# Attention values with full-width stationary blocks and one shared accumulation per pair of heads

## The edit

The values' stationary blocks become 128 columns wide. Head r of a pair has its 33 used columns at 64r, and the rest of its block is zero. The 16 matmuls of a pair then all write the whole bank and add into one accumulation, begun by the first matmul of head 0 and closed by the last of head 1. Before, each head had an accumulation of its own in half of the partitions. The buffer `va` is twice as large; the fills, ScalarE's copy of the high part and GpSimd's subtraction of the low part now come in two pieces, one for each r.

```diff
-        va = part([P, RT, NH, OW], f16)
+        va = part([P, RT, NH // 2, 2, 2 * OW], f16)
...
+        def heads_of(t, r):
+            return t[:, :, :, r, OW * r:OW * r + OW]
+        def vf_of(r):
+            return vf.rearrange("p j (q r) c -> p j q r c", r=2)[:, :, :, r]
...
-                    nc.gpsimd.memset(va.rearrange("p j n c -> p (j n c)").bitcast(f32), 0.0).then_inc(s["pool_chain"], 1)
+                    nc.gpsimd.memset(va.rearrange("p j q r c -> p (j q r c)").bitcast(f32), 0.0).then_inc(s["pool_chain"], 1)
                     pool.wait_ge(s["pool_chain"], 1)
-                    nc.gpsimd.memset(va[:, :, :, 2 * HD:2 * HD + 1], 1.0).then_inc(s["b_heads_set"], 1)
-                    pool.wait_ge(s["b_heads_set"], 1)
+                    for r in range(2):
+                        nc.gpsimd.memset(heads_of(va, r)[..., 2 * HD:2 * HD + 1], 1.0).then_inc(s["b_heads_set"], 1)
+                    pool.wait_ge(s["b_heads_set"], 2)
...
-                            nc.gpsimd.tensor_tensor(va[:, :, :, HD:2 * HD], vf, va[:, :, :, 0:HD], ALU.subtract
-                                                    ).then_inc(s["b_vlo_ready"], 1)
+                            for r in range(2):
+                                nc.gpsimd.tensor_tensor(heads_of(va, r)[..., HD:2 * HD], vf_of(r), heads_of(va, r)[..., 0:HD],
+                                                        ALU.subtract).then_inc(s["b_vlo_ready"], 1)
...
-                    act.wait_ge(s["b_heads_set"], 1)
-                    nc.scalar.copy(va[:, :, :, 0:HD], vf).then_inc(s["b_vhi_ready"], 1)
+                    act.wait_ge(s["b_heads_set"], 2)
+                    for r in range(2):
+                        ins = nc.scalar.copy(heads_of(va, r)[..., 0:HD], vf_of(r))
+                    ins.then_inc(s["b_vhi_ready"], 1)
...
-                                ins = nc.tensor.matmul(bank(6 + p % 2)[OW * r:OW * r + OW, t * MKQ:OWN],
-                                                       va[:, t, n, :], part_[n % PR][:, o:o + w],
-                                                       start=t == 0 and x == 0, stop=t == RT - 1 and x == 1,
+                                ins = nc.tensor.matmul(bank(6 + p % 2)[:, t * MKQ:OWN],
+                                                       va[:, t, p, r, :], part_[n % PR][:, o:o + w],
+                                                       start=r == t == x == 0, stop=r == 1 and t == RT - 1 and x == 1,
```

## What the kernel has to compute

```python
x = x + attn_a(layernorm(x))
x = x + ffn(layernorm(x))
x = x + attn_b(layernorm(x))      # changed here
x = x + ffn(layernorm(x))

# attn_b, x is (B, S, D) = (4, 512, 256)
q, k, v = ...                     # rope on q and k
scores = einsum('bhqd,bhkd->bhqk', q, k) / sqrt(16)
attn = softmax(where(causal, scores, min))
out = einsum('bhqk,bhkd->bhqd', attn, v)
```

## Baseline

| | before |
|---|---|
| measured, median of 3 (lowest, highest) | 292.1 us (284.89, 304.95) |
| profiled execution, its own time | 284.06 us |
| span of the profiled core (all: 277.3 to 282.3) | 282.3 us |
| TensorE matmul busy | 237.8 us (84%) |
| TensorE weight load busy (beside the matmuls) | 168.1 us (60%) |
| VectorE, ScalarE, GpSimd busy | 179.4, 97.3, 40.3 us |
| mean granted clock, 0 to 175 us | 0.91 |
| granted clock, 175 to 195 us | 1.00 |
| granted clock, 195 to 200, 200 to 205, 205 to 210 us | 0.73, 0.50, 0.74 |
| granted clock, 210 to 240 us | 1.00 |

### Profiler output for the unedited kernel

One profiled execution on the slowest core, in us unless ns is written; L12 is line 12 of the kernel. 1 busy time (PEld: TensorE's weight loads), 2 busy tenths in 40 slices (PEclk: granted clock), 3 DMA queues, 4 the chain that ended last, 5 costly groups with the idle time before them and its releaser, 6 DMA issues. The chain is left out here.

```text
span 282.3 us, 4311 instructions; the slowest of 8 cores (277.3 to 282.3 us)
## 1 busy us (share of the span) xinstructions
PE 237.8 (84%) x1653; PEld 168.1 (60%) x1653; DVE 179.4 (64%) x371; ACT 97.3 (34%) x163; POOL 40.3 (14%) x38
## 2 busy tenths in 40 slices
PE   8599996999200899999999968986999976799994
PEld 3289985997100465556665624633667765488883
DVE  3589819982999699987654566687334553223332
ACT  1235100003402345443444201526346682331330
POOL 1310000000500200000000031236234652000000
PEclk9989998999755599999999999999579999689999
DMA  6754940000058600000000000201500000000001
GB/s 136 185 146 138 228 129 2 2 0 0 0 50 83 199 6 0 3 0 0 2 0 0 3 5 0 65 21 54 115 3 0 5 0 2 0 1 2 0 2 37
DMA packets 17257, 11.48 MB, mean 41 GB/s; under 512 B 9554, under 2 KB 14802, under 8 KB 17234
## 3 DMA queue, kind: packets, MB, share of 16 engines
q1 hardware_dynamic: 17236, 11.20, 17.5%
HBM read 9.80 MB, written 1.38 MB: 40 GB/s over the span
## 5 line engine op out<-in xcount | busy, mean ns | idle before, releaser
L933 PE MATMUL banks<-row_memory,w_hi 128*128 128x256 f16 (+1 forms) x264 | 57.3, 329 | 0.0
L254 PE MATMUL banks<-w_hi 128*128 128x512 f16 x92 | 28.7, 460 | 26.0 <-PEq L836 21.0
L1010 DVE TENSOR_TENSOR arena<-arena 128x512 f16<-128x512 f32 x24 | 16.5, 689 | 31.4 <-ACT arena L900 31.4
L933 PEld LDWEIGHTS banks<-row_memory,w_hi 128*128 128x128 f16 x264 | 26.5, 100 | 14.4 <-ACT row_memory L886 0.9
L959 PE MATMUL banks<-w_hi,arena 128*128 128x256 f16 x192 | 35.0, 273 | 0.1
L628 PE MATMUL banks<-arena,con 128*128 128x128 f32 x256 | 31.7, 284 | 2.2 <-DVE arena L422 2.2
L254 PEld LDWEIGHTS banks<-w_hi 128*128 128x128 f16 x92 | 10.1, 114 | 38.5 <-issue 31.9
L628 PEld LDWEIGHTS banks<-arena,con 128*128 128x128 f32 x256 | 30.8, 200 | 2.8 <-DVE arena L422 2.6
L933 PE MATMUL banks<-row_memory,w_lo 128*128 128x256 f16 (+1 forms) x132 | 32.4, 329 | 0.0
L893 ACT ACTIVATE arena<-banks,c_ge 128x512 f32<-128x512 f32 x24 | 16.4, 685 | 45.6 <-PE banks L933 45.6
L1482 DVE TENSOR_REDUCE nmax<-banks 128x1 f32<-128x512 f32 (+1 forms) x32 | 16.3, 552 | 12.0 <-PE banks L1342 12.0
(11 more groups left out here) (162 smaller groups left out, 357.9 us busy)
## 6 DMA issues: line engine op xcount, KB each, us to landing
arena<-in_b_qkv_t SPq DMA_DIRECT2D x1, 1280.0 KB, 7.0
arena<-in_gate_scale_t SPq DMA_DIRECT2D x4, 256.0 KB
arena<-in_up_scale_t SPq DMA_DIRECT2D x4, 256.0 KB
arena<-in_down_scale_t SPq DMA_DIRECT2D x4, 256.0 KB
con<-in_consts SPq DMA_DIRECT2D x1, 529.0 KB, 16.4
row_memory<-in_x SPq DMA_DIRECT2D x4, 128.0 KB, 3.3
row_memory<-in_x_rows SPq DMA_DIRECT2D x1, 512.0 KB, 12.1
scratch<-arena SPq DMA_DIRECT2D x4, 128.0 KB, 5.2
```

The lines of the kernel that those rows point to most:

```text
L254: nc.tensor.matmul(o, w_hi[0][:, F - P:F], w_hi[0][:, F - ROWS:F], start=True, stop=True)
L933: ins = nc.tensor.matmul(o[:, g * rows:(g + 1) * rows][:, cols], w[:, c:c + P], xx[:, kt, cols], start=n == 0, stop=n == 3 * KT - 1)
L1010: nc.vector.tensor_tensor(il[i % R], inter[i % R], ih[i % R], ALU.subtract).then_inc(s["inter_lo_ready"], 1)
```

## Expected

TensorE was taken to set the pace for part of the second attention. Some 1.8 us gained less perhaps 0.2 us for ScalarE's split copy, about 1.6 us net, turned 284.1 into 282.5 us, range 279 to 290.

## Measured

Slower: a run takes 2.5% more time than it did.

| | before | after |
|---|---|---|
| measured, median of 6 | 291.17 us | 292.66 us |
| lowest, highest | 284.89, 304.95 us | 291.89, 294.22 us |
| ratio (95% interval) | | 1.0248 (1.0172 to 1.0324) |
| span of the profiled core | 282.3 us | 291.1 us |
| GpSimd busy | 40.3 us | 42.1 us |

The medians hardly differ because four of the six executions of the kernel before took 290.24 to 304.95 us; the ratio compares executions in which no die lags behind the other, 284.89 and 286.17 us against 291.89, 292.82 and 293.12 us. By it the changed kernel was 2.5% slower (1.7 to 3.2%). The forecast was 282.5 us.

What follows compares the result with a forecast made beforehand.

Steps and rivals of the forecast that it cites:

- the sum: Whole kernel: 284.1 us before, less a net gain of about 1.6 us, becomes 282.5 us.
- Its one rival on the clock: Start of the stage: TensorE idles longer, the lower-clock stretch grows by a further whole one, about 291 us; slower 0.07.
- A change of the stationary shape costs about 0.10 us: Second attention's values groups: about 0.10 + 0.04 us a head saved, 2.2 us over 16 heads, some 1.8 us kept.
- GpSimd clears a block twice as large: GpSimd's clear of the values buffer: twice as large, counted as nothing because GpSimd sat idle before its next pieces.
- The split subtraction costs nothing: GpSimd's low-part subtraction, 2.13 us in one piece: splitting it counted as nothing, since GpSimd then sat idle.
- The net gain of 1.6 us: Whole kernel: some 1.8 us from the stationary shape, less perhaps 0.2 us for ScalarE's split copy.
- The strongest way to the other side: Start of the stage: longer clear and extra instructions, TensorE idles longer, lower-clock stretch grows, about 291 us; slower 0.07.

## Afterwards

### Why the prediction was wrong

The main cause of the measured 2.5% is the granted clock, not the work. In the profiled execution of the changed kernel all eight cores were granted 0.81 from about 177 to 180 us on, wherever they were not at 0.50, while the kernel before had 1.00 there. From the start of the filler matmuls ahead of the second attention to its end, the slowest core took 126.3 us (164.76 to 291.1). The slowest core of the same program, profiled on another occasion at 1.00, took 113.6 us (167.66 to 281.3), and that of the kernel before 115.9 us (166.44 to 282.3). Of the 12.7 us, some 10 are the price of 0.81: the core that was at 0.50 after 180 us for hardly longer than in the execution at 1.00 (about 12 against 11 us) took 123.8 us. The rest goes with the longer time that the slowest core spent at 0.50 (20 us). Without the level the change is a small gain: 0.9953 (0.9922 to 0.9984) and 0.994 (0.9907 to 0.9974) in two later comparisons, 282.1 and 282.3 us.

What brought 0.81 on is not settled. The two profiled executions of the changed kernel at 1.00, and the kernel before with its clear doubled, had the same longer idle time and the same fall of the clock at 170 us and no 0.81 after it; the wide blocks ran in all 17 executions of the two later comparisons, without a core under a mean clock of 0.91. In the first comparison 0.81 started about 20 us ahead of the first wide block. So neither the idle time nor the wide blocks bring it on by themselves. Whether the change makes it more frequent is open: in the first comparison three of seven executions of the kernel before took 284.06 to 286.17 us and the other four 290.24 to 304.95 us (their cores' clocks are not on record), while all seven of the changed kernel had at least six cores at a mean clock of 0.874 or less. Neither kernel was run again where the level was frequent. The Trainium skill, TensorE: Matmul & The Clock Gate, "Seeing it yourself", describes a peak-current limiter that takes a whole die to 13/16 of the clock once three of its cores run dense matmuls. The size agrees (0.81). But from 100 to 160 us TensorE was busy nearly all the time and granted 1.00 on all cores of both kernels, the 17 later executions of the changed kernel on all eight cores show no mean clock under 0.91, and in four of the seven executions of the first comparison two neighbouring cores stayed at 0.92 to 0.94 beside six at 0.87 or less, so neither its condition nor the whole die held here as a rule.

- The step that failed, for the 2.5%: the sum took the kernel before at its own clock, 284.1 us, and subtracted the gain from it, so it left the granted clock as it was. Its one rival on the clock was a longer stretch at 0.50; a lower level in place of 1.00 was put at nothing. The runs showed 0.81 there, for some 10 us, six times the gain of 1.6 us that was forecast. No row of the trace of before shows the level, but the measured times of before, 284.89 to 304.95 us, showed that the kernel can lose as much, and the range up to 290 us left that out.
- A change of the stationary shape costs about 0.10 us, each values group pays one on entry and 0.04 us on leaving, 2.2 us over 16 heads, of which 1.8 us are left: right. At a clock of 1.00 a pair of heads takes 4.42 us in place of 4.74, 0.16 us a head. The first to the last values matmul took 33.5 us (202.6 to 236.1) in place of 35.6 (200.3 to 235.9) on the slowest cores, but these differ in their time at 0.50. Two cores with alike clocks in that stretch (about 5 us at 0.50), one of the kernel before and one of the changed kernel, took 34.8 and 33.0 us to the end of the last one: 1.8 us, as forecast. The Trainium skill, TensorEngine Tiling (Array Packing), "Key Properties", says that a change of tiling mode drains TensorE; the trace agrees, with 0.09 us at the hand-over from the mask matmul.
- GpSimd clears a block twice as large, but sat idle before its next pieces, so it counts nothing: this step failed too. The question was not whether GpSimd had time, but who runs beside it. The clear holds back VectorE's four normalizations (4.69 us in place of 2.99), and TensorE waits for them (3.45 us idle in place of 1.74). With the clear of the kernel before doubled and nothing else changed, the time rose by 0.9% and 1.0%; with only half of the changed kernel's clear ahead of the normalizations, the changed kernel took 0.9845 of the time before.
- The split subtraction costs nothing: wrong in sign. In one piece it held a VectorE instruction of 0.17 us for 1.40 us, and TensorE idle for 0.82 us behind it; in two halves VectorE gets in between and that idle time is gone.
- The net gain of 1.6 us: measured 1.4 and 1.7 us in the two later comparisons. That is luck, since two errors nearly cancel. The clear lost 2.2 and 2.9 us, forecast at nothing; the rest of the change gained about 4.5 us, forecast at 1.6. Of these 4.5 us, 1.8 are the width and 0.8 the idle time behind the subtraction. The remaining 2 us or so go with the shorter stretches at 0.50, 11.0 us after 180 us in place of 17.0 with the same clear. About 1.2 us of the gain fall after the last values matmul, in work that the change leaves alone. That the change shortens these stretches was seen on nearly every core, but by which step was not tested.
- The strongest way to the other side, that the start shifts, TensorE stands idle longer and the time at 0.50 grows, 291 us: the first half came true (idle 3.45 us, about 3.4 us at 0.50 after 170 us). But with the clear doubled alone it cost about 1%, not 2.5%, and the 291 us were reached by the other level.

### What to carry to other kernels

Before an operation of GpSimd is called free because GpSimd is idle, look at which VectorE instructions run at the same moment and who waits for them: clear buffers after the short VectorE work at the head of a stage, and try long GpSimd instructions in pieces where a short VectorE instruction runs beside them. Where a kernel switches between full-width and half-width stationary blocks at every few hundred nanoseconds, padding the half-width ones with zero columns was worth about 0.1 us a switch here, where TensorE set the pace, with no more columns to stream; price the larger buffer that has to be cleared. Read the granted clock of every window before a difference of some per cent is put down to the change, and repeat the comparison on another chip when a level appears that the other kernel does not have. Count the time at each level too: part of a gain can be a shorter stretch at the lower one.

### What the runs showed of the hardware that was not expected

- A clear by GpSimd, which reads nothing, held back VectorE's 128x256 f32 `tensor_scalar` for as long as it lasted: the longest of four took 1.87 us beside a clear of 1.81 us, 3.58 us beside one of 3.52 us, and 0.41 us once the clear came later.
- Even a `tensor_scalar` of four elements a partition was held back: 1.40 us beside a GpSimd subtraction of 2.13 us, 0.51 us beside one in two halves, 0.17 us where it was not held.
- Moving the clear of the unchanged kernel behind the normalizations brought 1.3% (281.5 against 284.32 us), about twice the 1.5 us that VectorE saves.
- A third granted level of 0.81 held on all eight cores of one profiled execution for 90 to 98 us each, between stretches at 0.50; in 17 later executions of the same program on two chips no core's mean clock was under 0.91. Reduced clocks were not confined to that comparison: in four later executions, two of the kernel before and two of variants of the changed one, two to four cores had a mean of 0.78 to 0.85 and the time was 302 to 310 us. They were not profiled. At 0.81 the pair of heads takes 5.05 us (217.99 to 223.04), against 4.42 us at 1.00.
- The time at 0.50 followed the kernel. After 180 us it was 10.9 to 11.4 us on all 16 profiled cores of the changed kernel at 1.00, and 14.7 to 20.4 us on the 16 cores of the two profiles of the kernel before with its clear doubled. In the kernel before it was 17.0 us on seven cores and 10.2 us on one.
